# Interleaved batches with three slots each, transposes that sum the pair products, another order of the queues

**Profile.** One profiled execution on the slowest core, in us unless ns is written; L12 is line 12 of the kernel. 1 busy time (PEld: TensorE's weight loads), 2 busy tenths in 40 slices (PEclk: granted clock), 3 DMA queues, 4 the chain that ended last, 5 costly groups with the idle time before them and its releaser, 6 DMA issues.

```text
span 128.3 us, 2277 instructions; the slowest of 8 cores (126.9 to 128.3 us)
## 1 busy us (share of the span) xinstructions
PE 113.2 (88%) x792; PEld 100.3 (78%) x792; DVE 94.8 (74%) x248; ACT 57.4 (45%) x147; POOL 58.3 (45%) x72
## 2 busy tenths in 40 slices
PE   6993998999999999999999999799068998999960
PEld 6882757799999999799898999689056787987950
DVE  0208594879866789898999856769978998766831
ACT  3100308807930698653372964967104253126600
POOL 0000344999695593439709890483943400101001
PEclk9999599988888999999999999999998699999999
DMA  3799969995689920003998100000000000000101
GB/s 91 93 283 419 318 249 300 225 298 206 142 277 341 346 92 0 0 5 137 268 321 301 40 0 0 0 5 5 0 0 0 0 0 0 5 0 0 41 0 41
DMA packets 8122, 15.55 MB, mean 121 GB/s; under 512 B 560, under 2 KB 4272, under 8 KB 8112
## 3 DMA queue, kind: packets, MB, share of 16 engines
q1 hardware_dynamic: 8112, 15.42, 38.6%
HBM read 15.16 MB, written 0.26 MB: 120 GB/s over the span
## 4 chain that ended last, share of the span: by engine, by line
PE 48%; DVE 18%; DMA 15%; issue 9%; ACT 4%; SPq 2%; POOL 1%; POOLq 0%; DVEq 0%; ACTq 0%
DMA gu_raw<-in_gu 9%; DMA consts<-in_consts 6%; DVE u L1023 5%; PE bank L368 5%; PE bank L398 5%; PE bank L370 4%; PE bank L369 4%; PE bank L464 3%; PE bank L424 3%; PE bank L366 3%; PE bank L465 2%; PE bank L525 2%; PE bank L526 2%; PE bank L605 2%; DVE bank L916 2%
## 5 line engine op out<-in xcount | busy, mean ns | idle before, releaser
L910 DVE TENSOR_TENSOR crossed<-bank,consts 128x512 f32<-128x512 f32 x16 | 11.0, 690 | 10.8 <-DMA consts<-in_consts 4.8
L1228 POOL TENSOR_TENSOR wq_lo<-wq_raw,wq_hi 128x1024 fp32r<-128x1024 f32 x3 | 7.1, 2378 | 17.1 <-ACT wq_hi L715 17.1
L732 ACT ACTIVATE prob<-prob,nmax 128x128 f32<-128x128 f32 x32 | 12.4, 391 | 4.4 <-DVE nmax L937 4.4
L1233 POOL TENSOR_TENSOR prob<-prob,rinv 128x512 f32<-128x512 f32 x8 | 9.2, 1154 | 11.3 <-DVE rinv L943 11.3
L916 DVE TENSOR_TENSOR bank<-bank,consts 128x512 f32<-128x512 f32 x16 | 11.2, 698 | 0.3
L926 DVE TENSOR_TENSOR rot<-bank,crossed 128x512 f32<-128x512 f32 x16 | 11.0, 689 | 0.4
L1243 POOL TENSOR_TENSOR kv<-ctxT 128x128 f32<-128x128 f32 (+7 forms) x32 | 10.5, 367 | 0.0
L398 PEld LDWEIGHTS bank<-rot 64*128 64x128 f32 x128 | 8.1, 195 | 2.6 <-DVE rot L926 1.4
L398 PE MATMUL bank<-rot 64*128 64x128 f32 x128 | 9.7, 293 | 0.5 <-DVE rot L926 0.5
L937 DVE CUSTOM_DVE_ANT_0 prob<-bank,consts 128x128 f32<-128x128 f32 x32 | 7.4, 286 | 3.7 <-PE bank L398 3.6
L1228 POOL TENSOR_TENSOR wv_lo<-wv_raw,wv_hi 128x1024 fp32r<-128x1024 f32 x3 | 7.3, 2437 | 4.7 <-ACT wv_hi L715 4.7
(11 more groups left out here) (129 smaller groups left out, 331.0 us busy)
## 6 DMA issues: line engine op xcount, KB each, us to landing
wv_raw<-in_w_v SPq DMA_DIRECT2D x4, 512.0 KB, 8.1
wo_raw<-in_w_o SPq DMA_DIRECT2D x4, 512.0 KB, 8.0
gu_raw<-in_gu SPq DMA_DIRECT2D x4, 512.0 KB, 10.4
wq_raw<-in_w_q SPq DMA_DIRECT2D x3, 512.0 KB, 6.3
wk_raw<-in_w_k SPq DMA_DIRECT2D x3, 512.0 KB, 4.9
toe<-in_toe SPq DMA_DIRECT2D x2, 640.0 KB, 7.0
toe<-in_toe SPq DMA_DIRECT2D x2, 384.0 KB, 9.5
down_raw<-in_down SPq DMA_DIRECT2D x1, 640.0 KB, 8.2
```

The costliest lines, as they stand in the source:

```text
L732: e = nc.scalar.activation(prob[i % 2][:, j], prob[i % 2][:, j], ACT.Exp, bias=nmax[i % 2][:, j:j + 1], scale=-1.0, accum_out=rsum[i % 2][ ...
L910: nc.vector.tensor_tensor(to, at, sines.unsqueeze(2).to_broadcast([P, 2, LOCAL, SEQ]), ALU.mult).then_inc(cross_set, 1)
L1228: nc.gpsimd.tensor_tensor(lo, raw, hi.bitcast(F32), ALU.subtract).then_inc(lo_set[name], 1)
```

**Timings so far.**

- median of 3 runs: 130.13 us (129.53 to 130.76)
- span of the profiled execution, slowest core (no other time is given for it): 128.3 us
- spans of the eight cores: 126.9 to 128.3 us
- TensorE matmul busy: 113.2 us, 88%
- VectorE busy: 94.8 us, 74%
- ScalarE busy: 57.4 us, 45%
- GpSimd busy: 58.3 us, 45%
- bytes moved by the core's DMA: 15.55 MB

**Reference program.**

```python
q, k, v = x @ w_aq, x @ w_ak, x @ w_av          # 16 heads of 128, 128 tokens
p = softmax(mask(rope(q) @ rope(k).T / 128))
x = layernorm(x + (p @ v) @ w_ao)
kv = ctx[:, h, i] * ctx[:, h, j]                # 16 groups of 8 channels, all pairs i, j
y = causal_convolution(kv, ssm_kernel) + kv * D
x = layernorm(x + sum_i(y[i, j] * x[h, i]))
x = layernorm(x + shared_mlp(x) + top2_of_8_experts(x))
```

**Patch.** Projections rotate through four banks where they used two, with other waits. Rotated queries and keys and the values are held in three slots for each batch apart, and the units keep their order. The tables of the rotation become a transfer of their own (`waves`), split from `consts`; x, the tables and group 0's weights come from one array. x by tokens is no longer loaded: transposes of xT put it into the bank of the output projection. The rows of z and x1 are summed in PSUM by transposes that accumulate, so the reductions and u are gone, and the sums of x and x2 on VectorE too. The splits of the weights are dealt out anew among VectorE, ScalarE and GpSimd, and all queues are reordered.

```diff
 # PSUM banks, loads
-    ps_qk = bank[2:4]
-    ps_v = ps_pT = bank[4]
+    ps_qk = [bank[i] for i in (2, 1, 3, 0, 1, 3, 2, 0, 1, 3, 2, 0, 1, 2, 3, 1)]
+    ps_v = {(0, 0): bank[4], (0, 1): bank[4], ...}
...
-            sp.dma_start(xT_raw, xT_d).then_inc(xT_in, 16)
             load("q0a")
+            load_first("xT", xT_raw.rearrange("p k b t -> p (k b t)"), xT_in)
             load("k0a")
-            sp.dma_start(consts, consts_d).then_inc(consts_in, 16)
             load("q0b")
+            load_first("waves", waves, waves_in)
+            load("v0")
             load("k0b")
-            load("v0")
             load("q1")
             load("k1")
-            sp.dma_start(ctxT, ctxT_d).then_inc(ctx_x_in, 16)
             load("v1")
+            load("q2")
+            load("k2")
+            sp.dma_start(consts, consts_d).then_inc(consts_in, 16)
+            sp.dma_start(ctxT, ctxT_d).then_inc(ctx_in, 16)
+            load("v2")
             load_toe(0)
-            sp.dma_start(x_tok, x_d).then_inc(ctx_x_in, 16)
...
 # a wait inside project_qk becomes waits in the order below
-                if n >= 2:
-
-                    pe.wait_ge(rotated, n - 1)
...
             def put_x(b):
-                pe.wait_ge(consts_in, 16)
-                pe.wait_ge(ctx_x_in, 2 * 16)
-                nc.tensor.matmul(ps_r[b], ident, x_tok[:, b], start=True, stop=False)
+                for k in range(BLK):
+                    mm = nc.tensor.matmul(ps_r[b][:, k * P:(k + 1) * P], xT_raw[:, k, b], ident, start=k == 0, stop=False,
+                                          is_transpose=True)
+                mm.then_inc(x_seeded, 1)
...
             def put_x1_back(b):
-                pe.wait_ge(x1_set, b + 1)
-                clear_u_bank(b)
-                nc.tensor.matmul(ps_n[b][:, DIM:], ident, x1[b], start=True, stop=False)
+                pe.wait_ge(x1_put, b + 1)
+                for k in range(BLK):
+                    row = z[b][:, k, GDIM].rearrange("p g c -> p (g c)")
+                    nc.tensor.matmul(ps_n[b][:, DIM + k * P:DIM + (k + 1) * P], row, ident, start=k == 0, stop=False,
+                                     is_transpose=True)
             def add_rows(b):
-                pe.wait_ge(upper, UPPER_DONE[b] - 1)
-                pe.wait_ge(lower, LOWER_DONE[b] - 1)
-                for r in range(ROWS_TURNED[b]):
+                pe.wait_ge(upper, b + 1)
+                pe.wait_ge(last_made, b + 1)
+                pe.wait_ge(lower, b + 1)
+                for r in range(GDIM):
                     for k in range(BLK):
                         row = z[b][:, k, r].rearrange("p g c -> p (g c)")
-                        nc.tensor.matmul(ps_n[b][:, DIM + k * P:DIM + (k + 1) * P], row, ident, start=False, stop=False)
+                        mm = nc.tensor.matmul(ps_n[b][:, DIM + k * P:DIM + (k + 1) * P], row, ident, start=False,
+                                              stop=r == GDIM - 1 and k == BLK - 1, is_transpose=True)
+                mm.then_inc(rows_added, 1)
-            def turn_u(b):
...
 # TensorE's order, its first third and the part with batch 0's second norm
+            pe.wait_ge(xT_in, 16)
             project_qk(0)
             project_qk(1)
             project_qk(2)
+            project_v(0, 0)
             project_qk(3)
-            project_v(0, 0)
-            scores(0)
+            pe.wait_ge(v_copied, 1)
+            project_v(0, 1)
             project_qk(4)
-            project_v(0, 1)
             project_qk(5)
-            scores(1)
             project_qk(6)
+            pe.wait_ge(rotated, 4)
             project_qk(7)
+            pe.wait_ge(v_copied, 2)
+            project_v(1, 0)
+            pe.wait_ge(rotated, 5)
+            project_qk(8)
+            pe.wait_ge(v_copied, 3)
+            project_v(1, 1)
+            scores(0)
...
             mix(7)
             out_proj(6)
-            turn_u(0)
+            add_rows(0)
             out_proj(7)
             turn_x2(0)
+            put_x2(0)
+            turn_x1(1)
             shared_gate_up(0)
-            turn_x1(1)
             gate_up(0, 0)
             gate_up(0, 1)
+            put_x1_back(1)
+            add_rows(1)
             gate_up(0, 2)
...
 # VectorE: add_x, add_x2 and sum_products go; the order of the early part
-            def sum_products(b):
-                src = z[b][:, :, ROWS_TURNED[b]:GDIM if ROWS_TURNED[b] else GDIM + 1].rearrange("p k i g c -> p k (g c) i")
-                nc.vector.tensor_reduce(u[b].rearrange("p k g c -> p k (g c)"), src, AX_X, ALU.add).then_inc(u_set, 1)
...
             set_zeros()
-            set_xT_lo()
+            dve.wait_ge(waves_in, 16)
             cross(0)
             scale(0)
+            cross(1)
             rotate(0)
-            cross(1)
             scale(1)
+            dve.wait_ge(rotated, 1)
+            cross(2)
+            set_xT_lo()
+            scale(2)
             rotate(1)
-            cross(2)
-            scale(2)
+            set_lo("q1")
             rotate(2)
+            set_lo("k1")
+            dve.wait_ge(rotated, 2)
             cross(3)
...
```

More of the change, by code:

```diff
@@ L47 @@
 KV_GROUPS = GROUPS // KV_STEPS
[L51 to L55, removed]
 POOL_COLUMNS = 4
@@ L111, in joined, with program @@
         return both, raw
-def program(nc, xT_d, x_d, ctxT_d, w_q, w_k, w_v, w_o, toe_d, gu_d, down_d, consts_d, out):
+def program(nc, first_d, ctxT_d, w_q, w_k, w_v, w_o, toe_d, gu_d, down_d, consts_d, out):
     keep = Map(nc, (nc.sbuf_base + 31) // 32 * 32)
[L117 to L120, removed]
+    consts = keep("consts", [P, 2 * P + EXPERTS + GROUPS])
+    ident, mask = (consts[:, i * P:(i + 1) * P] for i in range(2))
+    iota, skip = consts[:, 2 * P:2 * P + EXPERTS], consts[:, 2 * P + EXPERTS:]
+    waves = keep("waves", [P, 3 * P])
+    sines, cos = waves[:, 0:2 * P].rearrange("p (h t) -> p h t", h=2), waves[:, 2 * P:]
     half_neg = keep("half_neg", [P, 1])
+    x_at = keep.offset
     xT_hi, xT_lo = (keep(f"xT_{n}", [P, BLK, LOCAL, SEQ], F32R) for n in ("hi", "lo"))
     xT_raw = keep("xT_raw", [P, BLK, LOCAL, SEQ])
-    x_tok = keep("x_tok", [P, LOCAL, DIM])
+    wo_late = Map(nc, x_at).joined("wo3", HEADS_AT_ONCE)
+    keep.offset = max(keep.offset, x_at + 2 * 4 * HEADS_AT_ONCE * DIM)
     ctxT = keep("ctxT", [P, BLK, LOCAL, SEQ])
@@ L133, in program @@
     w_end = keep.offset
-    for i in range(RING):
+    for i in range(WO_BUFS):
         wo.append(keep.joined(f"wo{i}", HEADS_AT_ONCE))
+    wo.append(wo_late)
     gu_hi, gu_lo, gu_raw = keep.split("gu", [P, BLK, GU_COLS])
@@ L145, in program @@
     rot_at = keep.offset
-    rot = keep("rot", [P, RING * 2 * HEAD_PAIRS, 2, LOCAL, SEQ])
+    rot = keep("rot", [P, sum(HELD) * 2 * HEAD_PAIRS, 2, SEQ])
     z = [Map(nc, at)(f"z{b}", [P, BLK, GDIM + 1, GROUPS, GDIM]) for b, at in enumerate((kv_at, rot_at))]
@@ L151, in program @@
     crossed = [keep(f"crossed{i}", [P, 2, LOCAL * SEQ]) for i in range(2)]
-    v = [[keep(f"v{i}_{b}", [P, WIDE]) for b in range(LOCAL)] for i in range(RING)]
+    v = [[keep(f"v{b}_{i}", [P, WIDE]) for i in range(HELD[b])] for b in range(LOCAL)]
     prob = [keep(f"prob{i}", [P, HEADS_AT_ONCE, SEQ]) for i in range(2)]
@@ L182, in program @@
     bank = [nc.alloc_psum_tensor(f"bank{i}", [P, WIDE], F32)[:] for i in range(8)]
-    ps_r = [bank[b][:, 0:DIM] for b in range(LOCAL)]
-    ps_qk = bank[2:4]
-    ps_v = ps_pT = bank[4]
+    ps_r = [bank[i][:, 0:DIM] for i in (0, 1)]
+    ps_qk = [bank[i] for i in (2, 1, 3, 0, 1, 3, 2, 0, 1, 3, 2, 0, 1, 2, 3, 1)]
+    ps_v = {(0, 0): bank[4], (0, 1): bank[4], (1, 0): bank[4], (1, 1): bank[4], (2, 0): bank[4], (2, 1): bank[4], (3, 0): bank[4], (3, 1): bank[4]}
+    ps_pT = [bank[i] for i in (4, 4, 4, 4, 4, 4, 4, 4)]
     ps_s = [bank[5], bank[7]]
[L187 to L193, removed]
+    ps_o = [bank[i] for i in (6, 6, 6, 6, 6, 6, 6, 6)]
+    ps_y = [bank[i] for i in (6, 6, 6, 6, 6, 6)]
+    ps_x1 = [bank[i] for i in (5, 0)]
+    ps_n = [bank[i] for i in (4, 5)]
+    ps_shared = [bank[i] for i in (6, 0)]
+    ps_g = [[bank[i] for i in (3, 1, 4, 3)], [bank[i] for i in (3, 7, 0, 1, 6)]]
+    ps_h = [[bank[i] for i in (0, 1, 5)], [bank[i] for i in (4, 0, 1, 4)]]
+    ps_d = [bank[i][:, 0:DIM] for i in (2, 3)]
     semaphore = nc.alloc_semaphore
-    xT_in, consts_in, ctx_x_in = (semaphore(n) for n in ("xT_in", "consts_in", "ctx_x_in"))
+    xT_in, waves_in, consts_in, ctx_in = (semaphore(n) for n in ("xT_in", "waves_in", "consts_in", "ctx_in"))
     toe_in = [semaphore(f"toe_in{i}") for i in range(len(TOE_LOADS))]
@@ L213, in program @@
         "stats_set", "moments_set", "var_set", "rstd_set"))
[L214 to L217, removed]
+    shared_gated, shared_silu_set, shared_h_set, top_set, at_set, atf_set, tanh_set, sig_set, chosen, probs_set = (semaphore(n) for n in (
+        "shared_gated", "shared_silu_set", "shared_h_set", "top_set", "at_set", "atf_set", "tanh_set", "sig_set", "chosen", "probs_set"))
```

(183 more changed lines are left out.)

590 lines of the change are left out of this document (218 added, 372 removed).

**Predicted.** TensorE was taken to bound most of the kernel, with two holes to shorten. 3.4 + 1.5 - 2.0 + 2.0 + 1.0, about 5.9 us off 130.13, gave 124.2 us; range 119.5 to 128.5.

**Effect.** New time over old: 0.946, so faster.

The changed kernel takes 124.06 us (median of four runs, 122.61 to 134.29), the kernel before 130.44 us; the ratio is 0.946 with a 95% interval from 0.935 to 0.957, so 5.4% faster, some 7 us. All ratios and the times quoted for the experiments leave out executions with two or more cores at a granted clock (the share of TensorE's full clock that the chip allows) near 0.81 nearly throughout, as cores 4 and 5 in the one of 134.29 us, and those over 1.5% above the fastest of their kernel, as 125.38 us; the other two took 122.61 and 122.75 us. The profiled execution took 122.75 us and spans 121.0 us on its slowest core. The prediction was 124.2 us.

What follows compares the result with a forecast made beforehand.

Steps and rivals of the forecast that it cites:

- The step on batch 0's sum: Late, transposes of u wait for VectorE's reduction: 3.4 us of wait credited, 2.0 us charged for added transposes on full TensorE.
- The net term: For batch 0's rows summed by transposes: 3.4 us of wait less 2.0 us of transposes, 1.4 us.
- The step on batch 1: Removing batch 1's VectorE reduction was credited with 1.5 us, estimated as half of its 2.84 us.
- The step on the early wait: Early, a group 0 projection waits for a rotation with two banks; four banks and earlier value projections credited 2.0 us.
- the guess of 1.0: Adds of x and x2 and bank waits in the middle of the kernel, guessed to bring 1.0 us.
- the weight splits and the queues: Weight splits dealt out anew among the engines were counted as nothing in the forecast sum.

**Why the time was right and half of its terms were not.**

**The main cause.** The part from x1 of batch 0 to the last matmul fell from 39.9 to 41.4 us (the eight cores of the second execution of the kernel before) to 36.1, some 4.4 us by the medians of the cores, 40.5 and 36.1, and two parts of the change are each necessary for it: batch 0's sum by transposes in place of VectorE's reduction, and VectorE's products that take x1 from PSUM. (On core 1, whose clock did not fall in either execution of the kernel before, the stretch took 39.9 us, so some 0.5 of the 4.4 us is an estimate of the clock's part.) With the reduction of batch 0 put back into the changed kernel it took 39.5 to 39.9 us. With VectorE's products reading x1 from SBUF again, and not from the PSUM bank, it took 41.0 to 42.1 us, and the whole kernel 127.88 and 129.50 us, as before the change. The transposes alone, in the old queues, brought the kernel before 1.0 us for batch 0 (ratio 0.992, 0.987 to 0.997) and 1.7 us for both batches (0.987, 0.981 to 0.993). Taking away either part costs 3.7 or 5.0 us by the medians, together more than the 4.4, so the gain is not a sum of parts. The operand in PSUM alone in the old queues, and the splits and queue order dealt out anew by themselves, were not tried. The Trainium skill, page "SBUF — State Buffer", section "Who interferes with whom", states that a VectorE instruction with two SBUF inputs contends with a GpSimd instruction that reads SBUF, and one with at most one SBUF input, outside certain modes, does not. The traces agree: three short products begun during the same split on GpSimd took 2.10 us with two SBUF inputs and 0.57 us with one.

**The step on batch 0's sum, 3.4 us of wait credited and 2.0 us of transposes charged.** It treats the wait for the reduction as time that comes free. In the old queues 1.0 us came free: GpSimd still had a split of 2.37 us to finish before the reciprocal root of the norm (variance ready at 90.61 us, root at 91.82). In the new ones the stage from x1 to x2 is 3.1 us shorter, with the transposes inside it: the charge of 2.0 us did not fall due, since the eighteen took 2.29 us where the reduction took 4.11. The net term was forecast at 1.4 us and measured at 1.0 in the old queues, and at 3.4 to 3.7 when the reduction was put back into the new ones.

**The step on batch 1, 1.5 us.** Half of the reduction's 2.84 us was too much: with both batches on transposes the kernel gained 0.7 us more than with one, by two ratios whose intervals overlap, and 0.8 from x1 to the last matmul on cores whose clock did not fall (39.2 and 38.4 us).

**The step on the early wait, 2.0 us.** The wait is gone and the time is not. The 2.0 us were read on the slowest core; in a second execution of the kernel before the same wait was 0.6 to 2.3 us over the eight cores. With three banks and the values moved ahead, in the kernel before, two cores at full clock reached x1 0.9 us sooner, and a new wait of 0.7 to 0.8 us stood ahead of the first transposes of the probabilities, and one of 0.7 to 1.5 us at the loads of the first weights, where the second execution before had at most 0.8. In the changed kernel the eight cores need 69.1 to 70.9 us to x1, in an execution of the kernel before with full clock there on seven of eight cores 70.3 to 71.9: by the medians, 69.7 and 70.4, some 0.7 us for the early part and the middle together, where 3.0 were forecast (2.0 and the guess of 1.0). What takes back the rest of the 2.0 us, beyond these two waits, stays open.

**What the sum left out.** It counted nothing for the weight splits and the queues, and that is where the balance lies: 1.1 us when a split left the way of a reciprocal root, 1.73 us given back when the same split met VectorE's subtraction (2.95 us for 1.22), 5 us for the operand in PSUM. It also left out the clock. TensorE fell to 0.50 of its clock, its 1.2 GHz level, behind the wait for the reduction on six of the eight cores in one execution of the kernel before and on four in the other, and on none of the changed one ahead of its last 3 us. Two cores of the first execution give the price, core 1 at full clock and core 2 not (stretch, its length, busy us of TensorE's matmuls and weight loads, VectorE, ScalarE and GpSimd, granted clock, DMA):

```profile
92.00:102.00 10.00, 8.54 (x48) 6.82 (x48) 8.52 (x28) 3.17 (x12) 4.08 (x7) 1.00 0.00 0
```

```profile
92.00:102.00 10.00, 9.45 (x36) 8.10 (x36) 7.98 (x25) 2.04 (x8) 3.26 (x7) 0.56 0.00 0
```

From x2 to the last matmul core 1 needed 27.8 us, core 2 29.1: 1.3 us. Behind the early wait one core of eight fell too (core 3 of the second execution of the kernel before),

```profile
12.00:16.00 4.00, 3.58 (x10) 2.88 (x11) 2.75 (x5) 1.04 (x1) 0.58 (x1) 0.64 0.97 314
```

and that core was that execution's slowest: 127.3 us, where the others span 124.2 to 126.1. In the first execution it was core 4, again the slowest. The changed kernel's cores lie between 119.7 and 121.0. The metric is the slowest core, so the closer cores are part of the gain: the slowest lies 1.7 us above the median core in the second execution of the kernel before and 0.8 in the changed one. Of the 7 us the 4.4 are shown by taking parts away; the 0.7 are the difference of two executions whose cores overlap; the other 2 us are argued, from this spread and from the stretch at 0.81 in the first trace.

The forecast of 124.2 us was met by luck: terms that were too large (1.5 us for batch 1 against some 0.7, 3.0 for the early part and the middle against 0.7) made up for gains that it did not see.

**What the change gives back.** The cast of 128x2 numbers that holds up batch 0's expert weights took 2.81 us instead of 0.17, ending with GpSimd's split, and TensorE then waits 1.7 us. That the split holds the cast up is inferred from these ends; to move that split was not tried.

**What to carry to other kernels.**

A wait that the profile shows is worth at most what the next engine in its chain allows: follow the chain past it, on the queue of each engine that the result passes through, before crediting it. Where VectorE and GpSimd both work from SBUF, give VectorE's second operand from PSUM if it lies there anyway, and look at which large GpSimd instruction can stand beside each short VectorE step on the path. Compare the stages core by core, and take a stretch at a low clock out of the comparison by a second execution before calling it the kernel's.

**What was not expected of the hardware.**

- A cast of two numbers per partition and a subtraction of 128x1024 on VectorE ended when a GpSimd split ended or one normal duration after: 2.81 us for 0.17, 2.95 for 1.22. Eight products took 5.14 us with two SBUF inputs, beside GpSimd's products and split, and 1.85 us with one, beside its products.
- Sixteen accumulating transposes of 128x128 in fp32 took 1.91 us, 0.12 each; with the two of x1's row, 0.38 us, they did the work of a VectorE reduction of 4.11 us.
- The granted clock stood at 0.81 on all eight cores for 7 to 15 us in one execution of the kernel before, not at all in the next, and for nearly the whole of one of the changed kernel. The Trainium skill, page "TensorE: Matmul & The Clock Gate", section "Seeing it yourself", describes a peak-current limit that takes a whole die to 13/16 of the clock; the level agrees with the traces, the rest not always: with three banks in the kernel before, cores 4 and 5 were at 0.81 for most of the span and cores 6 and 7 of the same die were not, and the stretch in the first execution ended at 31 to 41 us while matmuls went on.
